# Batch 0 of a macaron layer: the max tiles start eight steps later, the first eight heads' maxima go in two chains of four, and later max tiles go three in a step

**Profiler page.** How to read it: one execution, slowest core, us unless ns; L and a number is a source line. 1 busy time by engine, 2 the same in 40 slices (tenths; PEclk the granted TensorE clock), 3 DMA queues, 4 the chain that set the end, 5 groups by cost and what they waited for, 6 DMA issues and landing times. The chain is left out here.

```text
span 1116.8 us, 18629 instructions
## 1 busy us (share of the span) xinstructions
PE 1035.4 (93%) x6415; PEld 492.8 (44%) x6415; DVE 896.2 (80%) x1869; ACT 712.9 (64%) x1351; POOL 528.2 (47%) x574
## 2 busy tenths in 40 slices
PE   7778989999999999999999999999999999898896
PEld 5434334444444444444444444444444454333334
DVE  4567879888888889888988888898988888888413
ACT  2102767667676767677676767676676767676651
POOL 6444555647381845547282836456372716320200
PEclk9866999999999999999999999999999999999988
DMA  2110202020211102020201112020202011110000
GB/s 65 36 43 1 60 19 58 17 55 17 56 26 46 37 26 57 11 55 26 56 17 52 30 33 49 11 57 25 56 16 56 17 41 32 29 43 11 3 10 9
DMA packets 27325, 38.14 MB, mean 34 GB/s; under 512 B 8096, under 2 KB 9760, under 8 KB 27232
## 3 DMA queue, kind: packets, MB, share of 16 engines
q1 hardware_dynamic: 26656, 36.17, 12.5%
q10 hardware_dynamic: 576, 0.79, 0.3%
HBM read 5.34 MB, written 4.19 MB: 9 GB/s over the span
## 5 line engine op out<-in xcount | busy, mean ns | idle before, releaser
L559 DVE TENSOR_REDUCE neg_max<-max_ps 128x1 f32<-128x512 f32 x1024 | 668.6, 683 | 131.5 <-PE max_ps L708 128.5
L488 ACT ACTIVATE probs<-exp_ps 128x512 f32<-128x512 f32 x1024 | 556.3, 597 | 194.2 <-PE exp_ps L696 193.2
L708 PE MATMUL max_ps<-k_op,q_op 32*128 32x512 f32 x1024 | 326.2, 504 | 10.0 <-DVE neg_max L559 9.0
L696 PE MATMUL exp_ps<-q_op,k_op 32*128 32x512 f32 x1024 | 318.4, 497 | 17.4 <-ACT probs L488 16.3
L724 PE MATMUL pv_ps<-probs,v_aug 128*32 128x512 f32 x2048 | 274.5, 608 | 1.2 <-ACT probs L488 1.2
L696 PEld LDWEIGHTS exp_ps<-q_op,k_op 32*128 32x128 f32 x1024 | 127.1, 182 | 257.0 <-ACT probs L488 181.3
L435 POOL TENSOR_SCALAR var_eps<-mean_var 128x4 f32<-128x4 f32 x48 | 11.8, 245 | 288.4 <-DVE mean_var L623 288.4
L708 PEld LDWEIGHTS max_ps<-k_op,q_op 32*128 32x128 f32 x1024 | 129.6, 184 | 29.4 <-DVE neg_max L559 24.4
L754 PE MATMUL dense_ps<-w_downT,hid 128*128 128x128 f32 x768 | 102.5, 285 | 6.1 <-DVE hid L602 4.5
L754 PEld LDWEIGHTS dense_ps<-w_downT,hid 128*128 128x128 f32 x768 | 91.6, 194 | 21.6 <-issue 15.9
L527 ACT ACTIVATE tanh<-dense_ps 128x512 f32<-128x512 f32 x96 | 57.7, 601 | 63.6 <-PE dense_ps L747 61.6
(11 more groups left out here) (120 smaller groups left out, 1133.7 us busy)
## 6 DMA issues: line engine op xcount, KB each, us to landing
q_op<-q_hi SPq DMA_DIRECT2D x128, 64.0 KB
k_op<-k_hi SPq DMA_DIRECT2D x120, 64.0 KB
x_in<-L_attn_x SPq DMA_DIRECT2D x16, 256.0 KB, 2.7
q_op<-q_lo SPq DMA_DIRECT2D x64, 64.0 KB
out<-y_out SPq DMA_DIRECT2D x16, 256.0 KB, 2.0
k_op<-k_lo SPq DMA_DIRECT2D x60, 64.0 KB
q_op<-zeros SPq DMA_DIRECT2D x64, 16.0 KB
q_op<-max_rows SPq DMA_DIRECT2D x64, 16.0 KB
```

The source lines that it names most:

```text
L488: nc.scalar.activation(probs[:, t, hs, :], exp_ps[n % N_EXP][:], ACT.Exp).then_inc(exp_done, 1)
L559: nc.vector.tensor_reduce(neg_max[x // PAIR_TILES][:, t, 4 * half + hs:4 * half + hs + 1], max_ps[m % N_MAX][:], AX_X, ALU.max, negate=Tru ...
L696: nc.tensor.matmul(exp_ps[n % N_EXP][:], operand["k"][b % 2][head_strip(hs), g, tile(t)], operand["q"][b % 2][head_strip(hs), g, :], start ...
L708: nc.tensor.matmul(max_ps[m % N_MAX][:], operand["q"][b % 2][head_strip(hs), g, tile(t)], operand["k"][b % 2][head_strip(hs), g, :], start ...
```

**Old kernel.**

| what | value |
|---|---|
| median of 3 runs | 1115.44 us (1112.85 to 1115.61) |
| the profiled execution: time, span | 1118.75 us, 1116.8 us |
| TensorE busy | 1035.4 us, 93% |
| VectorE busy | 896.2 us, 80% |
| ScalarE busy | 712.9 us, 64% |
| GpSimd busy | 528.2 us, 47% |
| 1024 max reductions on VectorE (L559) | 668.6 us, 683 ns each |
| 1024 exponentials on ScalarE (L488) | 556.3 us, 597 ns each |

**Computes.**

```python
x = x + 0.5 * ffn(layernorm(x))          # silu(x Wg) * (x Wu), then Wd; hidden 384; int weights / 127
x = x + attn(layernorm(x))               # q, k, v; rotary on q and k
x = x + 0.5 * ffn(layernorm(x))
# in attn, for each batch (16) and head (16):
s = q @ k.T * scale                      # 512 x 512
p = softmax(s)                           # exp(s - max of the row) / sum
o = p @ v
```

**Change tried.** For batch 0, max tiles 0 to 15 (heads 0 to 3) go two in a step from step -13 on; max tiles 16 to 63 go three in a step from step -5 on. At step 11, with max tile 64, the order is the former one again. The first eight heads' maxima are handled as two halves of four heads: "neg", "maxT" and "rows" once at steps -6 and -4, and once at steps 0 and 2. The first exp tile waits for the first half only, exp tile 16 for the second.

```diff
+def max_at(m):
+    if m < 4 * T:
+        return (m - LEAD) / 2 + 4 * T // 2
+    if m < TILES:
+        return (4 * T - LEAD) / 2 + 4 * T // 2 + (m - 4 * T) / 3
+    return (m - LEAD) / 2
 def plan():
-    at = {}
+    at, maxima = {}, {}
+    for m in range(B * TILES):
+        maxima.setdefault(math.floor(2 * max_at(m) + 1e-9), []).append(("max", *divmod(m, TILES)))
...
+            if b == 0 and x == 0 and what in ("neg", "maxT", "rows"):
+                for half, then in enumerate((when, {"neg": 0, "maxT": 2, "rows": 2}[what])):
+                    at.setdefault(then, []).append((what + "Half", b, half))
+                continue
...
-            if 0 <= n + LEAD < B * TILES:
-                out.append(("max", *divmod(n + LEAD, TILES)))
+            out += maxima.get(n, [])
...
+                elif what == "rowsHalf":
+                    wait_read(sp, ("maxTHalf", b, p))
+                    move(operand["q"][n][MAX_ROW:P:16, p, :], max_rows[0][0:8, :]).then_inc(maxrows_placed[0], 16)
...
+                elif what == "maxTHalf":
+                    wait_dense(act, st)
+                    wait(act, maxrows_placed[0], 16 * x)
+                    nc.scalar.copy(max_rows[0][0:8, :], dense_ps[bank(st)][0:8, :]).then_inc(dense_read[bank(st)], 1)
...
+                elif what == "negHalf":
+                    m = neg_max[0][:, :, 4 * x:4 * x + 4]
+                    parts = max_parts[0][:, :, 8 * x:8 * x + 8].rearrange("p t (h y) -> p t h y", y=2)
+                    dve.wait_ge(max_done, 4 * T * (x + 1))
+                    nc.vector.tensor_copy(parts[:, :, :, 0].bitcast(F32R), m).then_inc(negmax_hi, 1)
+                    dve.wait_ge(negmax_hi, x + 1)
+                    nc.vector.tensor_tensor(parts[:, :, :, 1].bitcast(F32R), m, parts[:, :, :, 0],
+                                            ALU.subtract).then_inc(negmax_ready, 1)
...
-                    if i == 0 and g % 2 == 0:
+                    if i == 0 and b == 0 and g < 2:
+                        pe.wait_ge(maxrows_placed[0], 16 * (g + 1))
+                    elif i == 0 and g % 2 == 0:
                         pe.wait_ge(maxrows_placed[g // 2], 32 * (b + 1))
...
+                elif what == "maxTHalf":
+                    pe.wait_ge(negmax_ready, x + 1)
+                    for t in range(T):
+                        ins = nc.tensor.transpose(dense_ps[k][0:8, tile(t)], max_parts[0][:, t, 8 * x:8 * x + 8], ident[:])
+                    ins.then_inc(dense_ready, 1)
```

More of the change, by code:

```diff
@@ L99 @@
 WARM = {("gate1", 0, 0): 2, ("xT2", 0, 0): 6, ("kT", 0, 0): 5, ("xT3", B - 1, 0): 6, ("gate2", B - 1, 0): 2}
-DENSE_USERS = ("maxT", "oT", "xT1", "xT2", "xT3", "kT", "qT", "attnT", "proj", "down1", "down2", "qkv",
+DENSE_USERS = ("maxT", "maxTHalf", "oT", "xT1", "xT2", "xT3", "kT", "qT", "attnT", "proj", "down1", "down2", "qkv",
                "gate1", "gate2", "up1", "up2")
@@ L571, in run @@
                     nc.vector.tensor_copy(parts[:, :, :, 0].bitcast(F32R), m).then_inc(negmax_hi, 1)
-                    dve.wait_ge(negmax_hi, 2 * b + x + 1)
+                    dve.wait_ge(negmax_hi, 2 * b + x + 2)
                     nc.vector.tensor_tensor(parts[:, :, :, 1].bitcast(F32R), m, parts[:, :, :, 0],
@@ L710, in run @@
                                      start=True, stop=True).then_inc(maxscore_ready, 1)
+                elif what == "maxTHalf":
[3 more added lines that the diff above has]
+                    ins.then_inc(dense_ready, 1)
                 elif what == "maxT":
-                    pe.wait_ge(negmax_ready, 2 * b + x + 1)
+                    pe.wait_ge(negmax_ready, 2 * b + x + 2)
                     for t in range(T):
```

**Estimate beforehand.** Up to step 11, VectorE (0.62 us a reduction) and TensorE's ordered dense work alternate as limit. Front gain -7, moved reductions +5, second half's transpose, copy and transfer +0.5: some -1.5 us, 1113.9 us, range 1109.5 to 1117.5 us.

**Effect.** The kernel now needs 0.78% more time.

The changed kernel took 1124.37 us, the median of 8 runs (1118.66 to 1132.53), against 1115.73 us for the kernel before in the same rounds: 1.0078 times as long, with a 95% interval of 1.0053 to 1.0102. It is slower by 8.6 us where 1.5 us less was forecast. The profiled execution took 1125.22 us.

What follows compares the result with a forecast made beforehand.

Steps and rivals of the forecast that it cites:

- That only the stretch up to step 11 matters: From the first max tile (58 us) to step 11 (about 127 us): the effect is the shift of step 11.
- A gain of 7 us at step -12, not 10: At the front: batch 3's statistics precede every max tile; step -12 about 7 us earlier, six reductions having been hidden.
- Five reductions more in steps -5 to -1: Five of sixteen moved reductions (9.8 us together) land here, where VectorE idles 2.8 us; all sixteen priced at 5 us.
- Eleven reductions more in steps 0 to 10: Eleven of sixteen moved reductions (9.8 us together) land here, where VectorE idles 4.4 us; all sixteen priced at 5 us.
- The way to the other side that was named: TensorE waits for the third max buffer in nearly every step, no idle time filled: 1118.7 us; slower overall, chance 0.15.

**Why the prediction was wrong.**

Some words first. A step of the plan holds two exp tiles, and exp tile 0 is in step 0. Max tiles go through three banks of PSUM, the memory that TensorE writes to; TensorE fills a bank, and VectorE frees it by reducing the tile.

The main cause, outright: among the first eleven exp steps the change puts 33 reductions where there were 22. In steps 5 and 6 VectorE becomes the limit, TensorE waits for max banks, and its clock then falls to half for some 17 us. In steps 0 to 10 it waits so ahead of ten of the 33 max tiles, 4.8 us with its weight loads, and ahead of none before. Exp tile 0 comes 3.8 us earlier, but from there to step 12 the kernel takes 37.8 us in place of 25.5 us.

Times from the first max tile, in us, from the profiles (that tile starts at 58.30, 56.57, 57.68, 61.00, 61.11 and 59.99 us, in the order of the rows):

| kernel | exp tile 0 | q transposes, step 3 | norm transposes, step 9 | max transposes, step 12 |
|---|---|---|---|---|
| before | 46.7 | 55.1 | 65.2 | 72.1 |
| changed | 42.8 | 54.2 | 70.2 | 80.6 |
| two chains alone, max tiles in the old order | 45.5 | 54.3 | 64.4 | 71.3 |
| changed, five unused matmuls in steps 4 to 8 | 42.9 | 54.0 | 69.0 | 78.1 |
| changed, 32 reductions over half the columns | 41.5 | 51.7 | 62.9 | 69.9 |
| changed, max tiles 32 to 63 in another order | 41.0 | 52.1 | 68.4 | 75.8 |

Up to exp tile 0 the changed kernel and the last three rows do the same work, so the spread of their first column, 41.0 to 42.9 us, is not from their edits. In the last two the clock was at full level for some 3 us on the way (from 76.0 and 74.7 us on), where it was at half in the other two.

- **That only the stretch up to step 11 matters: right.** The profile is 8.5 us later at step 12, and the measured time 8.6 us longer. Behind that point both profiled executions take the same 986 us to the end.
- **A gain of 7 us at step -12, not 10: right.** The first QKV matmul of batch 1 comes 11.4 us after the first max tile, where it was 18.0: 6.6 us. The input's transfer waited for GpSimd as reckoned, and VectorE waits 7.58 us for it.
- **Five reductions more in steps -5 to -1: right in kind, and the size is within its bounds.** From the gate matmuls of step -5 to exp tile 0 the kernel takes 16.7 us in place of 14.6, 2.2 us more; at 0.61 us each the five are 3.05 us.
- **Eleven reductions more in steps 0 to 10, of which VectorE's idle time, 4.4 us there, was to take the larger part: this step failed.** The prediction took 5 us for all sixteen moved reductions, as if two thirds of 7.2 us of idle time could be filled. From exp tile 0 to step 12 these eleven cost 12.3 us, almost twice their own 6.7 us. In the kernel before, 2.92 us of VectorE's waits in these steps were one gap, behind the dense matmuls of step 1 (a down projection of a later batch), and no more than three banks of max tiles can be ready there. In steps 4 to 8 it had no gap at all, from 115.84 to 122.98 us, and there a third reduction in a step had no room. TensorE then waited for VectorE, and behind that VectorE for TensorE at half clock: VectorE's waits for max tiles in steps 0 to 10 rose from 4.3 to 7.3 us.
- **The clock was left out of the sum.** With five unused matmuls put into TensorE's waits in steps 4 to 8 the clock held to 132 us, and the ratio to the kernel before went from 1.0078 to 1.0038, although the same five cost 0.53% with the max tiles in the order of the kernel before. The timed runs agree: the median granted clock is 0.962 in 8 runs of the changed kernel, 0.971 in 12 with the unused matmuls and 0.968 in 35 of the kernel before. The profiles show only two levels, full and half; so that is 85, 65 and 71 us at the lower one (for the changed kernel twice 0.038 of the median span of 1122.6 us). Over the 35 runs of before, a fitted line gives 0.29 us of span for each us at the lower level, so 14 us more are worth about 4 us, an estimate.
- **What the clock leaves.** Lines fitted through the runs of each kernel and read at the same granted clock, 0.968, give spans of 1119.0 us for the changed kernel, 1118.9 us with max tiles 32 to 63 in another order, 1115.8 us with the shortened reductions and 1115.0 us for the kernel before. So near 4 us of the loss, an estimate again, do not go with the clock of the run, and all but 0.8 us of them are gone where the reductions are shorter.
- **The way to the other side that was named, TensorE waiting for the third max bank, is the one that the trace shows,** though in six of the eleven steps and not in nearly every one. It was priced at 1118.7 us, VectorE's own time unfilled; with the clock it is 1124.4 us.

TensorE's waits as such are not what was lost. In the kernel before it waited in the same steps for ScalarE's exponentials, 9.5 us with its weight loads, and its clock, full from 111.2 us on, stayed; in the changed kernel that is 2.5 us. By the profile it is idle 1.6 us from exp tile 0 to step 12 where it was idle 2.2 us, and busy 36.2 us where it was busy 23.3 us.

What settles VectorE's reductions as the root of both halves: with 32 of them cut from 681 to 417 ns, over half the columns, the changed kernel took 1118.07 us, level with the kernel before (ratio 0.9991 to 1.0030), and in its profile the clock, at full level from 110.2 us on, did not fall again in these steps. The same cut with the max tiles in the order of the kernel before brought nothing (1116.80 against 1117.17 us). The split into two chains is free: alone it took 1117.14 us against 1117.09.

The Trainium skill tells of a kindred case, in "TensorE: Matmul & The Clock Gate", section "A second HAM failure mode: psum-queue depth-cycling": in another kernel, in bf16, TensorE idles in short bits between groups of matmuls while it cycles through PSUM banks, and its clock goes to and fro between the two levels. The trace here agrees in part: the waits of its matmuls ahead of the fall at 118.3 us were 0.20 to 0.36 us long, and all of them for a max bank. But the clock fell once and came back at 135.4 us, and in the kernel before waits of 0.46 and 0.65 us for ScalarE (at 117.89 and 121.10 us) did not bring it down.

What stays open: how much of the loss in a single run is clock and how much pace. From exp tile 0 to step 12 the profile with max tiles 32 to 63 in another order has 18.0 us at half clock where the changed kernel has 25.8 us, and takes 3.0 us less, some 0.4 us for each; by that the clock has 7.7 of the 12.3 us, more than the fitted line says. Open is also what it was in the work of 114 to 118 us that brought the clock down; and why the kernel with shortened reductions, 2.3 us ahead of the kernel before at step 12 in its profile, is not faster in the median of its runs. Of that lead 1.3 us come from the way up to exp tile 0, on which its clock stood higher than in the profile of the changed kernel.

**What to carry to other kernels.**

Idle time of an engine is room for more work only if the work can be there while it idles: look at where the gaps lie (here 2.9 of 4.3 us were one gap), at what the other engine does in those microseconds, and at how many buffers stand between the two. Work that is moved from a serial lead-in into a steady loop should be priced at the loop's own limit, step by step, and not against a window's mean idle time. Where such a loop makes TensorE wait, put the clock into the sum: look whether the stretch is at full level now, and what it would take at half.

**What the runs showed of the hardware that was not expected.**

- The clock fell with no long wait in front of it: from 114 to 118 us TensorE was busy 3.05 of 4 us by the profile, in 14 matmuls, with waits of 0.20 to 0.36 us. The kernel before was busy 3.00 of 4 us from 117 to 121 us, in 20 matmuls, with waits of 0.46 and 0.65 us for ScalarE, and its clock stayed.
- The changed kernel's runs spread over 14 us (1118.66 to 1132.53), and time goes with the mean granted clock of the run: 0.971 in the fastest, 0.953 in the two slowest.
- A cast of 128x16 on VectorE took 2.14 us at 81.95 us, while GpSimd was in an operation that ended at 84.05 us, and 0.16 us at 102.70 us with GpSimd idle; halving "neg" saved nothing in the first case.
